# A four-layer graph kernel: one memset per rest between gathers, and group heads read a group ahead

### What does this kernel compute?

```python
def reference(x, adj, ...):
    for layer in (L0, L1, L2, L3):
        h = maximum(layernorm(x), 0)
        x = x + layer(h, adj)
    return x
# L0: a = 0.5*adj, 0.5 more on the diagonal; relu(((a / rowsum) @ h) @ W.T + b)
# L1: hyperbolic mean: XW = mobius_matvec(W, h); gamma = 2/(1-|XW|^2)
#     (adj @ (gamma*XW)) / (adj @ (gamma-1)), then row-wise tanh/artanh scalings
# L2: y = h @ W.T + b;  top_k(adj, 32) per row;  max of y over these 32 rows
# L3: normalized adj + identity, gamma weights, (coef @ h), scalings, relu(u @ W + b)
```

### What does the change do?

The rest of POOL keeps its memset of 384 bytes per lane and loses the one of 1024; the counts of the semaphore `rested` are halved to match. In the first pass `see_head` compares the head with zero and takes its minimum as soon as the group before has been scanned, into one of two buffers, and counts `heads_seen`; the load that overwrites the group's first piece waits for that count, where it waited for the first scan of the group.

```diff
@@ -215,7 +215,6 @@
         far_own = [slots(i * (OWN_F + FAR_POOL), OWN_F) for i in range(2)]
         far_pool = slots(OWN_F, FAR_POOL)
         extra = slots(0, TOPK)
-        idle = D[:, 70 * P:72 * P].bitcast(u8)
         pfx = D[:, 71 * P:72 * P].rearrange("p (k f) -> p k f", f=PREFIX)
         FLAGR = D[:, N:N + 3 * NG].rearrange("p (a t) -> p a t", t=NG)
         ctlf = D[0:1, N + 3 * NG:N + 7 * NG].rearrange("p (a t) -> p a t", t=NG)
@@ -241,7 +240,8 @@
         cbase = part(TPG * NPC)
         pos = part(TPG * CW).rearrange("p (c r e) -> p c r e", r=TPG, e=8)
         keys = part(TPG * CW).rearrange("p (c r e) -> p c r e", r=TPG, e=8)
-        zero = part(TPG * PREFIX).rearrange("p (r k) -> p r k", r=TPG)
+        zero = [a.rearrange("p (r k) -> p r k", r=TPG) for a in
+                (GR[:, NT - 2:NT, :].rearrange("p t f -> p (t f)")[:, 0:TPG * PREFIX], part(TPG * PREFIX))]
         zcum = part(TPG * PREFIX).rearrange("p (r k) -> p r k", r=TPG)
         ones = part(PREFIX)
         top = part(TPG * 16).rearrange("p (r k) -> p r k", r=TPG)
@@ -321,6 +321,7 @@
         masked = sem("masked")
         keyed = sem("keyed")
         scanned = sem("scanned")
+        heads_seen = sem("heads_seen")
         agg_copied = sem("agg_copied")
         x_updated = sem("x_updated")
         h1_ready = sem("h1_ready")
@@ -433,7 +434,7 @@
                     sp.wait_ge(pair_transposed, 4 * (n - SLOTS + 1))
                     sp.wait_ge(masked, 2 * (n - SLOTS + 1))
                     if (n - SLOTS) % NPC == 0:
-                        sp.wait_ge(scanned, 2 * (n - SLOTS) + 1)
+                        sp.wait_ge(heads_seen, (n - SLOTS) // NPC + 1)
                 sp.dma_start(pieces[n % SLOTS], adj_v[n // NPC, n % NPC, :, :, :]).then_inc(piece_loaded[n % SLOTS], 16)
             def load_wide(q, s, k):
                 sp.wait_ge(piece_multiplied, q + 1)
@@ -513,9 +514,8 @@
             NO_REST = None
 
             def rest(so_far, held):
-                pool.wait_ge(rested, so_far + (2 * rests(0, held) + 2))
+                pool.wait_ge(rested, so_far + (rests(0, held) + 1))
                 pool.sem_inc(carrier["pool"], 1)
-                pool.memset(idle, 0).then_inc(rested, 1)
                 pool.memset(idle_end[:, :], 0).then_inc(rested, 1)
 
             def own_gathers(ring, rows, index, done, so_far):
@@ -533,7 +533,7 @@
                         share = most * (k + 1) // count - most * k // count
                         gather(ring[:, k, :], rows, index[:, k:k + 1], done, 16 * share)
                     if so_far is not NO_REST and rests(held + count, held + most):
-                        pool.sem_inc(rested, 2 * rests(held + count, held + most))
+                        pool.sem_inc(rested, rests(held + count, held + most))
                 if len(cuts) == 1:
                     leaf(cuts[0])
                     return
@@ -564,14 +564,14 @@
             for s in range(SGG):
                 pool.wait_ge(table_stored[s], 16)
             pool.wait_ge(head_stored, 16)
-            pool.memset(idle, 0).then_inc(rested, 2)
+            pool.memset(idle_end[:, :], 0).then_inc(rested, 1)
             with pool.Fori(0, (NG - 2) // 2) as i:
                 for k in range(2):
                     n = pool.value_load(CTL[0:1, 0, bass.ds(i * 2 + (k + 1), 1)], min_val=1, max_val=NEAR_POOL)
-                    near_gathers(k, n, i * 2 + (k + 1), i * (4 * RESTS_N) + 2 * k * RESTS_N)
+                    near_gathers(k, n, i * 2 + (k + 1), i * (2 * RESTS_N) + k * RESTS_N)
             n = pool.value_load(CTL[0:1, 0, NG - 1:NG], min_val=1, max_val=NEAR_POOL)
-            near_gathers(NG - 2, n, NG - 1, 2 * (NG - 2) * RESTS_N)
-            NEAR_RESTS = 2 * (NG - 1) * RESTS_N
+            near_gathers(NG - 2, n, NG - 1, (NG - 2) * RESTS_N)
+            NEAR_RESTS = (NG - 1) * RESTS_N
 
             for s in range(SGG, LATE):
                 pool.wait_ge(table_stored[s], 16)
@@ -604,9 +604,9 @@
                 for k in range(2):
                     n = pool.value_load(CTL[0:1, 1, bass.ds(i * 2 + (k + 1), 1)], min_val=1, max_val=FAR_POOL)
                     far_gathers(k + 1, n, i * 2 + (NG + k + 2), i * 2 + (k + 2),
-                                i * (4 * RESTS_F) + (2 * (k + 1) * RESTS_F + NEAR_RESTS))
+                                i * (2 * RESTS_F) + ((k + 1) * RESTS_F + NEAR_RESTS))
             n = pool.value_load(CTL[0:1, 1, NG - 1:NG], min_val=1, max_val=FAR_POOL)
-            far_gathers(NG - 1, n, 2 * NG, NG, 2 * (NG - 1) * RESTS_F + NEAR_RESTS)
+            far_gathers(NG - 1, n, 2 * NG, NG, (NG - 1) * RESTS_F + NEAR_RESTS)
 
         @block.tensor
         def _(pe):
@@ -1256,6 +1256,17 @@
             def small_of(g):
                 return s4p if g < NG - 1 else s4
 
+            def least_of(g):
+                return (6, 13)[g % 2]
+
+            def see_head(g):
+                n = g * NPC
+                dve.wait_ge(piece_loaded[n % SLOTS], 16 * (n // SLOTS + 1))
+                pk.mark(v.tensor_scalar(zero[g % 2], pieces[n % SLOTS][:, :, 0:PREFIX], 0.0, None, ALU.is_equal))
+                pk.mark(v.tensor_reduce(small_of(g)[:, least_of(g), :], pieces[n % SLOTS][:, :, 0:PREFIX], AX.X,
+                                        ALU.min))
+                pk.settle(tell=heads_seen)
+
             def pick(g):
                 found = cand[g % 2]
                 sp = small_of(g)
@@ -1267,8 +1278,8 @@
                 kfar = keys[:, far, :, :].rearrange("p c r e -> p (c r e)")
                 ts = slice(g * TPG, (g + 1) * TPG)
                 for r in range(TPG):
-                    pk.mark(v.tensor_tensor_scan(zcum[:, r, :], ones, zero[:, r, :], 0.0, ALU.mult, ALU.add))
-                pk.mark(v.tensor_scalar(sp[:, 5, :], sp[:, 6, :], 0.0, None, ALU.is_lt))
+                    pk.mark(v.tensor_tensor_scan(zcum[:, r, :], ones, zero[g % 2][:, r, :], 0.0, ALU.mult, ALU.add))
+                pk.mark(v.tensor_scalar(sp[:, 5, :], sp[:, least_of(g), :], 0.0, None, ALU.is_lt))
                 pk.settle()
                 yield
                 pk.mark(v.tensor_tensor(kf.rearrange("p (k e) -> p k e", e=8), cf.rearrange("p (k e) -> p k e", e=8),
@@ -1451,6 +1462,7 @@
 
             def adjacency_pass():
                 picks, sums, prep = iter(()), iter(()), iter(())
+                see_head(0)
                 for n in range(NPIECES):
                     g, c = n // NPC, n % NPC
                     if c == 0:
@@ -1464,10 +1476,6 @@
                                     for _ in prep:
                                         pass
                                     prep = prepare(first, end)
-                        dve.wait_ge(piece_loaded[n % SLOTS], 16 * (n // SLOTS + 1))
-                        pk.mark(v.tensor_scalar(zero, pieces[n % SLOTS][:, :, 0:PREFIX], 0.0, None, ALU.is_equal))
-                        pk.mark(v.tensor_reduce(small_of(g)[:, 6, :], pieces[n % SLOTS][:, :, 0:PREFIX], AX.X, ALU.min))
-                        pk.settle()
                     for h in range(2):
                         dve.wait_ge(keyed, n * TPG + (h + 1) * KROWS)
                         for r in range(h * KROWS, (h + 1) * KROWS):
@@ -1477,6 +1485,8 @@
                         next(picks, None)
                         next(sums, None)
                         next(prep, None)
+                    if c == NPC - 1 and g < NG - 1:
+                        see_head(g + 1)
                 for _ in picks:
                     pass
                 for _ in update(NG - 1):
```

### What did one profiled run look like?

The page is one execution under the profiler, slowest core; times in us unless marked ns, Lnnn a source line. Parts: engine busy times, 40 slices in busy tenths (PEclk is TensorE's granted clock), DMA queues, the critical chain, the costliest instruction groups (busy, mean ns, idle before and its releaser), DMA issues.

```text
span 3859.1 us, 76473 instructions
## 1 busy us (share of the span) xinstructions
PE 3449.7 (89%) x29444; PEld 3387.4 (88%) x29444; DVE 2559.8 (66%) x5491; ACT 1607.2 (42%) x3554; POOL 2561.0 (66%) x2448
## 2 busy tenths in 40 slices
PE   7999999999999999999999889823888888989894
PEld 6999999999999999999888889823788888888894
DVE  6788788888888884310665474367757758766757
ACT  6777787778778773311211121121111111112114
POOL 3999998989989982001875754638876678767500
PEclk9999999999999999999999999966999999989997
DMA  6999999999999998888778777733787778778682
GB/s 219 398 395 387 390 388 359 370 365 391 378 367 390 374 370 314 293 291 298 289 285 285 268 257 277 269 110 119 250 279 280 279 273 298 275 248 293 244 294 65
DMA packets 401324, 1155.22 MB, mean 299 GB/s; under 512 B 36717, under 2 KB 56110, under 8 KB 401006
## 3 DMA queue, kind: packets, MB, share of 16 engines
q1 hardware_dynamic: 360096, 1082.21, 75.3%
q0 software_dynamic: 31360, 64.29, 5.5%
q10 hardware_dynamic: 9550, 4.69, 0.4%
HBM read 874.19 MB, written 276.86 MB: 298 GB/s over the span
## 4 chain that ended last, share of the span: by engine, by line
PE 69%; DVE 13%; issue 7%; another core or an unknown queue 3%; ACT 3%; DMA 2%; POOL 2%; DVEq 0%; SPq 0%; POOLq 0%; ACTq 0%
PE psU L668 20%; PE psT L752 16%; PE psT L784 13%; PE psT L656 9%; PE psU L752 5%; PE psU L784 4%; DMA adj_turned<-ATS 2%; DVE agg L1685 2%; DVE HT L1681 1%; DVE D L1474 1%; DVE GR L1844 1%; POOL D L499 1%; POOL D L507 1%; DVE W L1685 1%
## 5 line engine op out<-in xcount | busy, mean ns | idle before, releaser
L499 POOL TENSOR_TENSOR D<-D,iota 128x512 f32<-128x512 f32 x1024 | 1307.0, 1308 | 114.9 <-ACT D L911 93.2
L668 PE MATMUL psU<-HB,ATS 128*128 128x129 f32 x8192 | 1008.5, 276 | 23.5 <-ACT ATS L904 20.0
L784 PE MATMUL psT<-ATS,PIECES 128*128 128x129 f32 x6144 | 832.9, 283 | 175.5 <-ACT ATS L1070 74.0
L668 PEld LDWEIGHTS psU<-HB,ATS 128*128 128x128 f32 x8192 | 961.6, 193 | 29.0 <-ACT ATS L904 21.6
L784 PEld LDWEIGHTS psT<-ATS,PIECES 128*128 128x128 f32 x6144 | 770.3, 198 | 201.3 <-issue 185.9
L752 PE MATMUL psT<-GR,PIECES 128*128 128x129 f32 x6144 | 802.0, 278 | 45.5 <-issue 43.7
L1474 DVE MAX8 D<-D 128x8 f32<-128x512 f32 x1024 | 643.3, 682 | 248.4 <-POOL D L499 240.7
L752 PEld LDWEIGHTS psT<-GR,PIECES 128*128 128x128 f32 x6144 | 745.6, 194 | 64.4 <-issue 62.8
L507 POOL DMA_INDIRECT D<-h_table,idx_own x624 | 611.6, 980 | 170.0 <-issue 151.4
L904 ACT ACTIVATE ATS<-psT 128x512 f32<-128x512 f32 x1024 | 556.5, 597 | 292.8 <-PE psT L656 183.0
L911 ACT ACTIVATE D<-PIECES 128x1024 f32<-128x1024 f32 x512 | 544.2, 1063 | 1.8 <-DVE D L1474 1.8
(11 more groups left out here) (410 smaller groups left out, 3042.6 us busy)
## 6 DMA issues: line engine op xcount, KB each, us to landing
PIECES<-adj_turned SPq DMA_DIRECT2D x512, 1024.0 KB
PIECES<-in_adj SPq DMA_DIRECT2D x256, 1024.0 KB
adj_turned<-ATS SPq DMA_DIRECT2D x512, 512.0 KB, 8.1
D<-h_table,idx_own POOLq DMA_INDIRECT x624
h_table<-HB ACTq DMA_DIRECT2D x8, 512.0 KB, 6.3
D<-h_table,idx_pool POOLq DMA_INDIRECT x215
out_x<-X SPq DMA_DIRECT2D x3, 1024.0 KB, 5.1
ATS<-h_table,idx_pool POOLq DMA_INDIRECT x117
```

Of the source, the lines that this page charges most:

```text
L499: pool.tensor_tensor(key, key, iota[:, :], ALU.mult).then_inc(keyed, 1)
L668: last = nc.tensor.matmul(sum4(r), AT[K % NAT][:, b * GROUP + r * P:b * GROUP + (r + 1) * P], HB[:, j, :], start=(j == 0 and r % 2 == 0), ...
L784: last = nc.tensor.matmul(acc(h, r), block_of(slot, b, r), Hc[par][:, jj, :], start=(jj == 0 and opens(r)), stop=(jj == CT - 1 and closes(r)))
```

### How long did it take before?

| what | value |
|---|---|
| median of 3 runs | 3872.96 us (3871.7 to 3878.14) |
| profiled execution | 3861.57 us, span 3859.1 us |
| TensorE busy, granted clock | 3449.7 us (89%), 0.958 of full speed |
| VectorE, ScalarE, POOL busy | 2559.8, 1607.2, 2561.0 us |
| TensorE idle ended by "issue", line 752 (layer 1) | 42.6 + 18.1 us |
| TensorE idle ended by "issue", line 784 (layer 3) | 67.8 + 19.0 us |
| longest single wait of TensorE (line 784, on `ATS` made at line 1070) | 74.0 us |
| wait of TensorE that ends near 2690 us (line 784, on `GR` of line 1842) | 8.4 us |
| POOL waits for lists of VectorE ahead of a rest | 235.4 us, 19 times |

### What did the forecast say?

The prediction took TensorE as the limit in the first pass and summed 18 us there and 7.7 us in the last layer's first chunk to about 26 us saved, forecasting 3847 us, range 3828 to 3866.

### Did it help?

The edit cost 19.9% of the run time.

The changed kernel takes 4643.62 us (median of 8 runs, 4640.65 to 4650.15); the kernel before takes 3873.02 us (median of 8 runs) beside it. The ratio is 1.1988, with a 95% interval of 1.1975 to 1.2001: 771 us slower. The profiled execution took 4647.69 us, its span is 4645.9 us, 786.8 us above the span before.

A forecast was written before the change was run, and what follows sets the result against it.

The forecast's parts named there:

- a shorter rest is idle time: Gather phases: POOL mostly waits for indices there, so shortening its rest only adds idle time; no gain counted from it.
- by a quarter, 37 us: TensorE's short "issue" stalls while gathers run, 147 us in all, might grow by 37 us, making the time 3884 us.
- The way to the other side: Strongest case against the forecast: gather bursts 13% closer together lengthen TensorE's issue stalls, giving 3884 us; slower had chance 0.07.
- 18 of 22.8 us: First pass: reading the head earlier frees the load held by VectorE's late first scan, recovering 18 of 22.8 us lost.
- three more pieces of slack: First pass: VectorE's lag itself stays after the head is read early, but gets three more pieces of slack.
- The 7.7 us in the last layer's first chunk: TensorE's 8.4 us wait for sums, chained through POOL's gathers: dropping the large memset from eight rests saves 7.7 us.

### Why was the prediction wrong?

The prediction was 3847 us, 26 us faster, with slower at a chance of 0.07. The kernel became 771 us slower: 4643.62 us against 3873.02 us.

**The main cause.** The rest between gathers was what kept TensorE running. Gathers that POOL issues every 1.25 us, with a short rest at every fifth, come at 1.31 us on average, and after about six of them TensorE starts one matmul every 1.4 to 2.8 us instead of nine a microsecond, until POOL stops. With the shorter rest put alone into the kernel before it took 4657.0 us; with the heads read ahead alone it took 3849.07 us (3865.3 us for the kernel before beside both). By time from one gather to the next, averaged over a run of gathers and its rest: 1.55 us, a short rest at every gather, gave 3698.0 us and 13.9 us of unexplained idle of TensorE; 1.50 us, the kernel before, 3873 us and 147.5 us; 1.42 us, one memset of 1024 bytes at every fifth, 4385.0 us and 302 us; 1.40 us, a short rest at every second, 4342.0 us and 334 us (on another chip); 1.31 us, the change, 4643.6 us and 773.7 us. Of the 786.8 us between the spans of the two traces, 626 us are such idle time, 147 us are matmuls that take longer, in part at the lower clock (granted 0.861 over the span, 0.958 before), and 22 us are waits for sums.

**That "a shorter rest is idle time" in the gather phases.** This step failed. It was argued from POOL alone: POOL mostly waits for its lists, so time saved on it is worth nothing and costs nothing. POOL does wait for lists, 235.4 us before and 1147.5 us now. But what it does with its time also acts on the others: the shorter rest made 626 us of idle time on TensorE. The sign was in the page: TensorE's idle time with no releaser, 147 us, lay only where gathers run; from 1480 to 1700 us, without gathers, it was busy for 220 of 220 us.

**That the stalls might grow "by a quarter, 37 us".** The way to the other side was named rightly, gathers closer together and more stalls, and its size was wrong by a factor of 17: the stalls grew by 626 us, to over five times. The quarter was a guess with no row behind it. The timeline of the kernel before would have shown that they build up inside each run of five gathers and are cleared in the rest; then the rest is what keeps them small, and cutting it lets them run on through the whole list.

**The first pass, 18 of 22.8 us.** The prediction had the load of a piece held by VectorE's late first scan, and took 18 us for freeing it. The mechanism was right in the main: the load's waits at that place went from 76.1 us to 21.1 us. The size isn't settled: the last product of the pass begins 7.2 us earlier, and the heads alone are worth 14 us (6 to 23) by the clock, which still holds 18. The "three more pieces of slack" that the prediction saw were not enough for VectorE's lag: ScalarE's masks now wait for VectorE's scans, 35.1 us where it was 1.8, and two stretches of 85 us that had been good lost 35 and 44 matmuls.

**The 7.7 us in the last layer's first chunk.** The prediction took them from a wait of 8.4 us of TensorE for sums, held up by the rests between the gathers. That wait is not in the list of the changed kernel, and it is there again, 8.4 us, with the old rest and the heads alone. But TensorE now comes to that chunk 259 us later (2915.5 us against 2656.1), so whether the shorter rest would have removed it by the way predicted isn't shown. Either way the term is a hundred times too small to matter.

The range was drawn around a sum whose largest risk had been given 37 us; nothing in it allowed for gathers so close that TensorE all but stops.

Two pages of the Trainium skill bear on this. "Perfetto Trace Analysis", in the section "DMA Instruction — SWDGE (GPSIMD)", says of DMAs issued by GpSimd that the profile's time of such an instruction ends when the last descriptor is written and not when the data has moved. The runs agree: half the bytes left it at 956 ns, from 959, and in the kernel before 3.78 us of transfer follow a gather of 0.95 us on the chain of waits (2676.24 us). "SBUF — State Buffer", in the section "SBUF: two separate sides", says that a DMA cannot be slowed by a compute operation and the other way round. For operations that are running the trace agrees: VectorE's on 1024 elements take 1.22 us in the stall and in the kernel before. What is late is their start, 16 matmuls in 26 us during gathers against 325 in 36 us without, and where it is held no run here shows.

### What carries over to other kernels?

A pause on an engine that isn't the bottleneck may be there for the others: before it is shortened, look at what the limiting engine does during it, and at idle time without a releaser that comes and goes with that engine's work. Here gathers from GpSimd at an even 1.55 us each, every one with its own short memset, cost TensorE nothing in layer 1 (busy for 500 of 500 us), while the same number at 1.31 to 1.50 us on average left it 147 to 774 us of idle time; so try the pace and the spread of the pauses. The loss isn't proportional to the pace: 13% less time between gathers made the kernel 20% slower.

### What of the hardware was not expected

Indirect DMAs issued by GpSimd at 1.25 us each, with a pause of 0.3 us more at every fifth, hold back the start of instructions on three engines. TensorE's weight loads and matmuls, with nothing to wait for, start mostly 0.7 or 1.4 us apart, as long as the gathers go on and about 3 us more (in one list the last gather ends at 1952.6 us, and full pace is back from 1955.8). VectorE's short operations, each waiting for the one before, go from 0.2 to 0.7 us apart (2261.72, 2262.44 and 2263.15 us), at 0.17 us each as ever. ScalarE's pairs of operations on eight tiles in a row break off with gaps (2.40 and 1.70 us from 1944.1 us on); such gaps, of over 0.2 us, stand 5 times in the trace of the changed kernel, 5 times with the shorter rest alone, 13 times with half rows, all at 1.31 us a gather, and not once in the traces at 1.40 us and more. So the hold isn't TensorE's alone.

It isn't the bandwidth of the DMA engines, which move 49 GB/s in one stall (1929 to 1955 us), and it isn't the bytes of a gather, since half of them left 748 us of idle time. Nor is it the number of transfers on the two queues that carry instructions: one has 174 in every run, the other 144 before, 173 after and 223 with a short rest at every gather, where TensorE doesn't stutter. What in a gather holds the engines, the descriptors, their semaphores or POOL's own part, stays open.
